# Attention scores on 64-row halves of the array, head groups stored per pass, and the bf16 split of the score maxima on GpSimd

## The diff under test

- The products of parts go down from nine pairs to six (`PAIRED`): 48 rows and 2 for the maximum. Heads 0 and 2 of a pass lie on partitions 0 to 49, heads 1 and 3 on partitions 64 to 113, so neighbouring transposed score products use different rows of the array. `score_half` (pass 0 only) uses the same stacks.
- q and k parts are stored in six copies, already in the order of the stack; each part is stored as soon as it is there, one head group at a time, each a pass ahead. Group stores of the second batch are issued by GpSimd. A stack's load is two DMAs per half and tensor, and the four loads of `qm` and `km` of a half become one each.
- GpSimd makes the two bf16 parts of the minima. VectorE's transposition stands after the first two maxima of the next half. SyncE and GpSimd each issue four DMAs of the result, in place of SyncE's four.
- The constant rows come from a memset of each `ks` on GpSimd in place of DMAs from `fill`.

```diff
-PROD = PARTS * PARTS * HD
-ROWS = 96
+PAIRED = ((0, 2), (0, 0), (0, 1), (1, 0), (1, 1), (2, 0))
+PROD = len(PAIRED) * HD
+ROWS = PROD + 2
+SIDE = 64
...
-        stacks = [[sb(f"{w}{n}", [ROWS, 2, QUAD, BANK], BF16) for w in ("qs", "ks")] for n in reversed(range(SETS))][::-1]
+        stacks = [[sb(f"{w}{n}", [P, 2, QUAD // 2, BANK], BF16) for w in ("qs", "ks")] for n in reversed(range(SETS))][::-1]
...
-        q_dram = nc.dram_tensor("q_dram", (PASSES, 2, PARTS, QC, BANK), BF16, kind="Internal").ap()
+        q_dram = nc.dram_tensor("q_dram", (PASSES, 2, len(PAIRED), QC, BANK), BF16, kind="Internal").ap()
...
+        def side(h, rows=ROWS):
+            return slice(SIDE * (h % 2), SIDE * (h % 2) + rows)
+        def maxima_rows(p, half, n, z):
+            return qs[p][SIDE * n + PROD:SIDE * n + ROWS, half].rearrange("r h (q t) -> r (h q) t", t=P)[:, :, 32 * z:32 * z + 32]
...
+            def load_stack(stack, dram, it, f, done):
+                for n in range(2):
+                    sp.dma_start(stack[side(n, PROD), f], dram[it, f].rearrange(
+                        "n (d h m) t -> m (n d) h t", d=HD, m=2)[n]).then_inc(done, 16)
...
             def store_maxima(it, p, half):
                 sp.wait_ge(s_nmax, 2 * it + half + 1)
                 for z in range(4):
-                    sp.dma_start(
-                        qs[p][PROD:PROD + 2, half].rearrange("n h (q t) -> n (h q) t", t=P)[:, :, 32 * z:32 * z + 32],
-                        nmax_t[32 * z:32 * z + 32, half, :]).then_inc(s_nrow[half], 16)
+                    sp.dma_start(maxima_rows(p, half, 0, z), nmax_t[32 * z:32 * z + 16, half, :]).then_inc(s_nrow[half], 16)
...
+            def maxima_parts(it, half):                    # GpSimd
+                w = 3 * (2 * it + half)
+                high, low = (nmax_p[:].rearrange("p (m n h q) -> p n h m q", m=2, n=2, h=2)[:, n] for n in range(2))
+                both = nmax[:, half].rearrange("p (h m q) -> p h m q", h=2, m=2)
+                pool.wait_ge(s_nmax, 2 * it + half)
+                pool.wait_ge(s_mstep, w + 1)
+                nc.gpsimd.tensor_copy(high, both).then_inc(s_mstep, 1)
+                pool.wait_ge(s_mstep, w + 2)
+                nc.gpsimd.tensor_tensor(low, both, high, ALU.subtract).then_inc(s_mstep, 1)
+            def store_maxima(it, p, half):                 # GpSimd
+                maxima_parts(it, half)
+                pool.wait_ge(s_nmax, 2 * it + half + 1)
+                for z in range(4):
+                    pool.dma_start(maxima_rows(p, half, 1, z), nmax_t[32 * z + 16:32 * z + 32, half, :]).then_inc(s_prow[half], 16)
...
+            def turn_maxima(done, half):                   # VectorE
+                dve.wait_ge(s_mstep, 3 * (done + 1))
...
+                nc.vector.transpose(nmax_t[:, half, :], nmax_p[:]).then_inc(s_nmax, 1)
...
                         qt, kk, pair = n // 4, n % 4 // 2, n % 2
+                        if n == 2 and not (whole and half == 0):
+                            turn_maxima(2 * it + half - 1, 1 - half)
                         dve.wait_ge(s_score, 32 * it + u + 1)
...
-                    dve.wait_ge(s_mstep, w + 1)
-                    nc.vector.tensor_copy(nmax_p[:, 0:16], nmax[:, half]).then_inc(s_mstep, 1)
-                    dve.wait_ge(s_mstep, w + 2)
-                    nc.vector.tensor_tensor(nmax_p[:, 16:32], nmax[:, half], nmax_p[:, 0:16], ALU.subtract).then_inc(s_mstep, 1)
-                    dve.wait_ge(s_mstep, w + 3)
-                    dve.wait_ge(s_nrow[half], 64 * it)
-                    nc.vector.transpose(nmax_t[:, half, :], nmax_p[:]).then_inc(s_nmax, 1)
...
                     if kt == 0:
                         pe.wait_ge(s_nrow[half], 64 * (it + 1))
+                        pe.wait_ge(s_prow[half], 64 * (it + 1))
...
-                        nc.tensor.matmul(ps[:, 4 + (first + n) % 3], ks[p][:, kt // 4, j, kt % 4 * P:(kt % 4 + 1) * P],
-                                         qs[p][:, half, j, :], start=True, stop=True).then_inc(s_st, 1)
+                        nc.tensor.matmul(ps[:, 4 + (first + n) % 3], ks[p][side(j), kt // 4, j // 2, kt % 4 * P:(kt % 4 + 1) * P],
+                                         qs[p][side(j), half, j // 2, :], start=True, stop=True).then_inc(s_st, 1)
```

More of the change, by code:

```diff
@@ L38 @@
 PARTS = 3
-PROD = PARTS * PARTS * HD
-ROWS = 96
+PAIRED = ((0, 2), (0, 0), (0, 1), (1, 0), (1, 1), (2, 0))
+COPIES = tuple(tuple(slice(r[0], r[-1] + 1, r[1] - r[0] if len(r) > 1 else 1) for r in
+                     ([n for n, pair in enumerate(PAIRED) if pair[kind] == part] for part in range(PARTS))) for kind in range(2))
+PROD = len(PAIRED) * HD
+ROWS = PROD + 2
+SIDE = 64
 ATT_SCALE = 1.0 / float(np.sqrt(np.float32(HD)))
@@ L133, in build_kernel @@
         parts = sb("parts", [P, 6, PARTS, BANK], BF16)
-        fill = sb("fill", [4 * (ROWS - PROD), 2, 2 * BANK], BF16)
-        blank = fill[:, 0, 0:BANK]
-        stacks = [[sb(f"{w}{n}", [ROWS, 2, QUAD, BANK], BF16) for w in ("qs", "ks")] for n in reversed(range(SETS))][::-1]
+        stacks = [[sb(f"{w}{n}", [P, 2, QUAD // 2, BANK], BF16) for w in ("qs", "ks")] for n in reversed(range(SETS))][::-1]
         qs, ks = ([pair[n] for pair in stacks] for n in range(2))
@@ L214, in build_kernel @@
         phase.close()
-        q_dram = nc.dram_tensor("q_dram", (PASSES, 2, PARTS, QC, BANK), BF16, kind="Internal").ap()
-        k_dram = nc.dram_tensor("k_dram", (PASSES, 2, PARTS, QC, BANK), BF16, kind="Internal").ap()
+        q_dram = nc.dram_tensor("q_dram", (PASSES, 2, len(PAIRED), QC, BANK), BF16, kind="Internal").ap()
+        k_dram = nc.dram_tensor("k_dram", (PASSES, 2, len(PAIRED), QC, BANK), BF16, kind="Internal").ap()
         o_dram = nc.dram_tensor("o_dram", (PASSES, P, SEQ), F32, kind="Internal").ap()
@@ L249, in build_kernel @@
         s_v = sem("s_v")
-        s_fill = sem("s_fill")
         s_set = [sem(f"s_set{n}") for n in range(SETS)]
@@ L259, in build_kernel @@
         s_nrow = [sem(f"s_nrow{n}") for n in range(2)]
+        s_prow = [sem(f"s_prow{n}") for n in range(2)]
         s_st = sem("s_st")
@@ L366, in part, with copies_of, copy_to @@
             return parts[:, u, n] if u < 6 else num_b[:, (PARTS * (u - 6) + n) * BANK:(PARTS * (u - 6) + n + 1) * BANK]
+        def side(h, rows=ROWS):
+            return slice(SIDE * (h % 2), SIDE * (h % 2) + rows)
+        def maxima_rows(p, half, n, z):
+            return qs[p][SIDE * n + PROD:SIDE * n + ROWS, half].rearrange("r h (q t) -> r (h q) t", t=P)[:, :, 32 * z:32 * z + 32]
+        def copies_of(u, part, group):
+            c, kind = PIECES[u]
+            dst = (q_dram, k_dram)[kind][4 * (c // 2) + group, c % 2, COPIES[kind][part]]
+            src = part_rows(u, slice(QC * group, QC * (group + 1)))[:, part].unsqueeze(1)
+            return dst.rearrange("n c t -> c n t"), src.to_broadcast([QC, dst.shape[0], BANK])
+        def copy_to(u, copy, groups):
+            c, kind = PIECES[u]
+            dst = (q_dram, k_dram)[kind][4 * (c // 2) + groups.start:4 * (c // 2) + groups.stop, c % 2, copy]
+            return dst, part_rows(u, slice(QC * groups.start, QC * groups.stop))[:, PAIRED[copy][kind]]
         def part_rows(u, rows):
@@ L544, in build_kernel @@
         STORED = (slice(0, P), slice(0, 3 * P // 4))
-        LOADS = 16 * 2 * (PARTS + 1)
-        HEAD_LOADS = 16 * 2 * 3 * QUAD
+        LOADS = 16 * 2 * 2 * 2
+        HEAD_LOADS = 16 * 2 * 2
+        STORES = 16 * PARTS
         @block.sync
@@ L563, in _ @@
                 sp.dma_start(t[:], i["L0_attn_" + b].rearrange("(o c) -> o c", o=1).to_broadcast([P, D])).then_inc(s_const, 16)
-            def fill_set(n):
-                for k, t in enumerate((qs[n], ks[n])):
-                    sp.dma_start(t[PROD:ROWS].rearrange("n f (a h) t -> n (f a) (h t)", h=2), fill[:, k]).then_inc(s_set[n], 16)
             def load_ffn_weights():
@@ L596, in load_scan_weights @@
                     sp.dma_start(wo_late[32 * j:32 * j + HD], wt[STORED[1].stop + HD * j:STORED[1].stop + HD * (j + 1), 5, :]).then_inc(s_wo, 16)
[L598 to L605, removed]
@@ L607, in load_heads @@
-            def load_heads(it, p, f):
[L609 to L624, removed]
+            def store_part(u, part, group=0):
+                sp.wait_ge((s_part1, s_part2, s_part3)[part], u + 1)
+                sp.dma_start(*copies_of(u, part, group)).then_inc(s_parts_out[u], 16)
@@ new lines, in store_group, with group_stored @@
+            def store_group(group):
+                for u in range(CHUNKS):
+                    for part in range(PARTS):
+                        store_part(u, part, group)
+            def group_stored(group):
+                for u in range(CHUNKS):
+                    sp.wait_ge(s_parts_out[u], STORES * (group + 1))
+            def load_heads(it, p, f):
+                for t, to in ((k_dram, km), (q_dram, qm)):
```

(99 more changed lines are left out.)

## The program it belongs to

```python
q, k, v = proj(Wq, bq), proj(Wk, bk), proj(Wv, bv)      # 2 x 16 heads x 1024 x 8
q = q * cos + rotate_half(q) * sin
k = k * cos + rotate_half(k) * sin
attn = softmax(einsum('bhqd,bhkd->bhqk', q, k) / sqrt(8), axis=-1)
out = einsum('bhqk,bhkd->bhqd', attn, v) @ Wo.T + bo
```

## Where the time went without the edit

| | |
|---|---|
| time, median of 3 runs | 907.4 us |
| the profiled execution's own time | 907.05 us |
| span of its profile | 905.3 us |
| busy: TensorE, VectorE, ScalarE, GpSimd | 779.2, 794.6, 686.4, 239.9 us |
| maxima, line 1240, 128x1024 | 224, 1219 ns each |
| exponentials, line 937, 128x512 | 512, 599 ns each |
| stretch 100 to 380 us: granted TensorE clock | 1.00 of full speed |
| stretch 45 to 60 us: granted TensorE clock | 0.50 of full speed |
| stretch 140 to 180 us: TensorE, VectorE, ScalarE, GpSimd busy | 38.73, 36.16, 32.37, 0.40 us of 40 |

### Its profile

How to read it: one execution, slowest core, us unless ns; L and a number is a source line. 1 busy time by engine, 2 the same in 40 slices (tenths; PEclk the granted TensorE clock), 3 DMA queues, 4 the chain that set the end, 5 groups by cost and what they waited for, 6 DMA issues and landing times.

```text
span 905.3 us, 12616 instructions
## 1 busy us (share of the span) xinstructions
PE 779.2 (86%) x4297; PEld 414.1 (46%) x4312; DVE 794.6 (88%) x752; ACT 686.4 (76%) x1298; POOL 239.9 (27%) x136
## 2 busy tenths in 40 slices
PE   7789999999999999999666677677575899999998
PEld 3312222212122122225445556666575688888886
DVE  5998899998899899997997979999999887888765
ACT  2406888888788788886557799999998578888884
POOL 3800000000000000010001357898986701422000
PEclk9958999999999999999798788999998899999999
DMA  5313132312122220011001334565554202222101
GB/s 136 89 46 100 50 107 69 106 53 74 36 81 67 65 60 13 13 40 47 0 1 25 118 122 149 181 218 187 186 174 149 89 24 71 94 71 70 56 37 47
DMA packets 41467, 75.16 MB, mean 83 GB/s; under 512 B 7588, under 2 KB 25324, under 8 KB 40764
## 3 DMA queue, kind: packets, MB, share of 16 engines
q1 hardware_dynamic: 41404, 74.36, 26.0%
HBM read 64.71 MB, written 8.31 MB: 81 GB/s over the span
## 4 chain that ended last, share of the span: by engine, by line
PE 50%; DVE 27%; ACT 11%; issue 9%; POOL 2%; DMA 0%; DVEq 0%; ACTq 0%; POOLq 0%
PE ps L1680 9%; PE ps L1707 9%; DVE nmax_k L1240 7%; PE ps L1969 6%; PE ps L1970 6%; PE ps L1971 6%; ACT dtb L1075 5%; PE ps L1651 4%; DVE hst L1409 4%; DVE nmax L1237 3%; ACT abar L1049 2%; PE ps L1867 2%; PE ps L1913 2%; PE ps L1790 1%; ACT prob L937 1%
## 5 line engine op out<-in xcount | busy, mean ns | idle before, releaser
L937 ACT ACTIVATE prob<-ps 128x512 f32<-128x512 f32 x512 | 272.5, 599 | 90.4 <-PE ps L1680 88.4
L1240 DVE TENSOR_REDUCE nmax_k<-ps 128x2 f32<-128x1024 f32 x224 | 262.3, 1219 | 28.2 <-PE ps L1651 27.0
L1680 PE MATMUL ps<-qs,ks 96*128 96x512 bf16 x512 | 159.4, 387 | 3.9 <-ACT prob L937 2.6
L862 POOL TENSOR_TENSOR hc<-hst,cbr 128x1024 f32<-128x1024 f32 x63 | 151.2, 2422 | 43.3 <-DVE hst L1409 22.7
L1409 DVE TENSOR_TENSOR_SCAN hst<-abar,ps 128x1024 f32<-128x1024 f32 x64 | 142.8, 2272 | 4.4 <-issue 1.9
L1707 PE MATMUL ps<-prob,vq 128*16 128x512 f32 x1024 | 134.6, 597 | 0.1
L1523 DVE TENSOR_TENSOR act_l<-act_t,act_h 128x1024 fp32r<-128x1024 f32 x64 | 91.8, 1444 | 34.5 <-ACT act_h L1172 34.5
L1075 ACT ACTIVATE dtb<-dtxt,bt 128x128 f32<-128x128 f32 x352 | 107.4, 394 | 2.9 <-PE ps L1867 2.9
L1680 PEld LDWEIGHTS ps<-qs,ks 96*128 96x128 bf16 x512 | 34.0, 97 | 153.0 <-ACT prob L937 121.7
L1168 ACT ACTIVATE act_t<-ps,b1t 128x512 f32<-128x512 f32 x128 | 81.8, 681 | 25.3 <-PE ps L1971 25.2
L1867 PE MATMUL ps<-ident,dtb 128*128 128x128 f32 x352 | 54.6, 303 | 45.7 <-DVE hst L1409 37.2
(11 more groups left out here) (221 smaller groups left out, 1125.1 us busy)
## 6 DMA issues: line engine op xcount, KB each, us to landing
cbr<-s_dram SPq DMA_DIRECT2D x64, 512.0 KB, 3.9
gate<-c_dram SPq DMA_DIRECT2D x5, 1024.0 KB, 4.7
qs<-q_dram SPq DMA_DIRECT2D x16, 288.0 KB
ks<-k_dram SPq DMA_DIRECT2D x48, 96.0 KB
o_dram<-o_sb SPq DMA_DIRECT2D x14, 256.0 KB, 2.4
gate<-c_dram SPq DMA_DIRECT2D x6, 512.0 KB, 4.0
wf<-in_L_ffn_w SPq DMA_DIRECT2D x8, 256.0 KB, 5.0
wfq<-in_L_ffn_w SPq DMA_DIRECT2D x8, 256.0 KB, 4.9
```

Source lines behind the costliest of these rows:

```text
L862: nc.gpsimd.tensor_tensor(hc[:, m % RING], hst[:, m % RING], cbr[:, m % RING], ALU.mult).then_inc(s_hc, 1)
L937: nc.scalar.activation(prob[:, n % 8], ps[:, 4 + (first + n) % 3], ACT.Exp, scale=ATT_SCALE).then_inc(s_exp, 1)
L1240: nc.vector.tensor_reduce(nmax_k[:, half, kk, 2 * pair:2 * pair + 2, qt], ps[:, 2 * pair:2 * pair + 2, :], AX.X, ALU.max, negate=True).the ...
L1680: nc.tensor.matmul(ps[:, 4 + (first + n) % 3], ks[p][:, kt // 4, j, kt % 4 * P:(kt % 4 + 1) * P], qs[p][:, half, j, :], start=True, stop=T ...
```

## Measured

Run time went down by 1.1%.

The changed kernel took 900.8 us, median of four runs (893.4 to 906.9), beside 907.3 us for the kernel before; the ratio is 0.989 (0.9845 to 0.9934). Ten later runs gave 899.3 us (892.5 to 903.9) and 0.9905 (0.9874 to 0.9936). So it is about 1% faster, and its executions differ by 14 us, where those of before differ by 6. The profile shown here is of the longest execution (906.9 us, span 905.1, which the ratio leaves out as disturbed); a second one (span 895.0) stands beside it wherever they differ, and what is concluded from the first alone was seen again in other kernels.

A forecast was written before the change was run, and what follows sets the result against it. The prediction took TensorE to bound the steps at 2.65 us, then VectorE at about 2.36 us after the change. 907 minus 33 (shorter halves) plus 17 (stalls) gave about 891 us, range 873 to 907.

The forecast's parts named there:

- Side by side, the pair of products costs one: Transposed score products in the passes: with neighbouring heads on separate array halves, a pair costs 0.22 us less, twice a step.
- The limit passes from TensorE to VectorE: Steps in the passes: TensorE falls from 2.65 to about 2.2 us, and VectorE becomes the limit at about 2.36 us.
- The term of the gain: Over 15 halves: about 2 us each from 8 shorter steps, some 0.4 us from relieving VectorE; 30 to 35 us in all.
- The stall: Each half's wait for its maxima after the later transposition: 1 to 1.5 us a half, 15 to 20 us in all.
- a chain of at least 4.2 us: From the later transposition to the maxima's landing, before a half's first product: at least 4.2 us, with about 3.6 us left.
- The 2.0 us to landing: End of the maxima's chain: the DMAs, after 2.67 us for SyncE to issue four, land about 2.0 us later.
- the start with its stores: Start of the kernel: more but earlier stores, counted as even, with no gain or loss.

## Review

### Why the prediction was right, and where a step missed

The forecast was 891 us, with 873 to 907 us as its range: 33 us gained by shorter halves, 17 us lost by waits for the rows of the maxima. Measured were 900.8 and 899.3 us, a gain of 7 to 8 us where 16 were forecast.

- **Side by side, the pair of products costs one: right.** 0.39 us where it was 0.61, and the step fell from 2.65 to about 2.4 us (forecast 2.36). The Trainium skill, "TensorEngine Tiling (Array Packing)", Available Configurations and Key Properties, lists two tiles of 64 rows each, and says that different tiles can run their matmuls in parallel; the trace agrees, with 0.39 us for the pair. With the four products reordered so that neighbours shared their rows, the pair took 0.60 us on 50 rows too, and an early half at full clock 20.95 us instead of 19.6.
- **The limit passes from TensorE to VectorE: right.** VectorE did six maxima in 7.15 us without a gap. With the part on the maxima alone, put into the kernel before, the halves were 20.9 to 21.2 us with steps of 2.56 us, and VectorE still waited; with the products side by side but the transposition early, they were 20.3 to 20.8 us. Only both together give 19.6, where before there were 21.6.
- **The term of the gain was mis-sized: 33 us forecast over 15 halves.** An undisturbed half gained 2.0 us, where the sum needs 2.2, and only passes 2 to 6, ten halves, show it: 16.3 and 14.0 us in two profiles. The half-speed clock at the start lasted 41.0 us, to 83.6 us, where it was 30.7, and the first half of pass 0 grew from 22.8 to 24.4 us. The last half has no maxima to do and takes 20.6 us at full clock, before and after.
- **The stall, forecast as 1 to 1.5 us in every half: wrong.** The forecast set a chain of at least 4.2 us, from the transposition to the landing of the maxima, against 3.6 us of room. The room is 3.9 us and the chain fits into it: in the half that was followed, SyncE's last DMA starts 2.1 us after the end of the transposition, GpSimd issues its four in 2.24 us, and the last of those has landed 3.6 us after it. The 2.0 us to landing in the forecast were those of 96 KB stores; GpSimd's 1 KB DMAs of the maxima land in 1.7 us (median; the profile has no landing for SyncE's). So 12 of 16 halves wait for nothing, and with the transposition late but stores and loads as before, one half waited, for 0.5 us. All waits for the maxima come to 12.2 us in one execution, 9.7 of them in pass 1, and to 7.7 in another, 3.7 in pass 1 and 2.5 in pass 4, where 17 were forecast; the clock at half speed stands behind the longer ones.
- **What the prediction did not have: transfers that get in the way of the maxima.** It counted the start with its stores as even and gave the later stores and loads no term. In passes 0 and 1 they now go out from two queues, GpSimd's in pieces of 128 KB. With SyncE issuing the maxima of pass 1, half 1, ahead of its stack loads the kernel took 890.0 us, 9 us less than the change, of which its profile puts some 2 us before attention, for a reason that is not known. With the bulk stores of GpSimd in flight ahead of the maxima TensorE waited 10.6 us; with those six stores moved a pass later, 2.6 us, and the kernel went from 902.1 to 893.2 us (4.7 us of that in pass 7, where one of the two profiles has a half-speed clock).

The main cause of the 1%: halves of 19.6 us in place of 21.6 (passes 2 to 6: 217.3 to 201.0 or 203.3 us), because neighbouring products share the array while VectorE is relieved. Against it stand passes 0 and 1, which take 1.5 or 9.7 us longer, with the longer half-speed clock at the start and the waits for the maxima of pass 1 behind stores and loads, and, in some executions, a half-speed clock in pass 7 (4.7 us). The total lay in the range because a gain and a loss were both forecast too large; that it did is in part luck.

The loads of `qm` and `km` made the wait at the start of pass 1. In the profile of span 895.0 the packet records of 110.5 to 114.5 us show about 46 packets of 1 KB started per half microsecond, 46 ns each, so an estimated 4.2 DMA engines at work (46 x 46 / 500), and the first packet of SyncE's maxima only at 116.1 us, 5.1 us after their first issue, where it is 1.3 to 1.4 us in pass 0. With the maxima issued ahead of these loads the wait of 3.0 us was zero. The Trainium skill, "DMA: Bandwidth & Descriptors", Why a DMA increments its semaphore by 16 and not by 1, says that a DMA from this queue runs on as many engines (up to 16) as divide the outermost dimension of both sides; that of these loads is 4 heads on the side of DRAM and 128 partitions on the other, and the packets agree.

What stays open: why the clock falls in pass 7 in some executions. Of nine profiles two have 13.7 us at half speed there; both had a wait of 7.1 us or more in pass 1, but a third with such a wait (transposition early) has not. With neighbours on the same rows the clock was at half speed into pass 7 anyway. Open too is what the wait at the start of pass 4, half 1, would give back: every kernel with the products side by side and the late transposition has it (1.2 to 2.7 us), behind SyncE's loads of weights and of a stack, and no run moved those.

### What to carry to other kernels

A small transfer on which the next stage waits must be put ahead of bulk transfers, in its own queue and in every other one: look in the trace for what is in flight when it goes out, not only at its own chain. Take a second profile where the times scatter; here it showed that one wait, 7.1 us in the first, hung on which of two engines came first and was 0.7 us in the other. Moving work off one engine pays only when the engine that ends the step next is relieved too: the part on the maxima alone gave 0.4 to 0.7 us a half, products side by side with the early transposition 0.8 to 1.2, both together 2.0.

### What the runs showed of the hardware

- TensorE's granted clock stayed at 0.50 (1.2 GHz) for 409.6 us although its records show it busy for 40.00 of 40 us, when products on 50 rows came one after another; with the products side by side, or on 96 rows one after another, it came back after each such fall or never fell between 80 and 430 us. The Trainium skill, "TensorE: Matmul & The Clock Gate", What's actually happening, ties the clock to how busy the engine has been recently. The busy time in this trace does not go with that: 40.00 of 40 us, and the clock stayed down. What decided it no run here shows.
- While GpSimd's stores were in flight (six of 128 KB, issue to landing 5.8 us, median), the last of SyncE's packets of 64 bytes started 6.7 us after the end of their issue; with those stores moved away it was 0.7 us. The Trainium skill, "DMA: Bandwidth & Descriptors", Queues, rings and completion order, says that each DMA engine takes turns between its queues, a whole packet at a time. The trace has both queues at work in that stretch, with shares of 44.2% and 13.2%, but no 64-byte packet of SyncE's started from 136.4 to 139.7 us, and whether taking turns explains so long a gap is not shown.
- The six bulk stores held the issue of others too: SyncE's four DMAs for the maxima took 3.76 us to issue beside them and 2.62 us otherwise, and two of its stack loads 4.5 and 5.1 us in two other kernels, where 1.2 is usual.
